# Exchanging one query and one key projection between two slots of an attention iteration

**Profiler page.** How to read it: one execution, slowest core, us unless ns; L and a number is a source line. 1 busy time by engine, 2 the same in 40 slices (tenths; PEclk the granted TensorE clock), 3 DMA queues, 4 the chain that set the end, 5 groups by cost and what they waited for, 6 DMA issues and landing times.

```text
span 1568.2 us, 45542 instructions
## 1 busy us (share of the span) xinstructions
PE 1542.6 (98%) x14030; PEld 1444.0 (92%) x14031; DVE 1179.0 (75%) x3734; ACT 1096.3 (70%) x3357; POOL 921.8 (59%) x1008
## 2 busy tenths in 40 slices
PE   8999999999999999999999999999999999999997
PEld 7999999999899999899999899988899999999996
DVE  4787777777787777787777777777788777777775
ACT  5777777677777677776777776767667667767764
POOL 3455656665665666665666565665365555555556
PEclk9999999999999999999999999999999999999999
DMA  6633222233222232222232222231799655555554
GB/s 214 162 92 94 74 74 83 88 105 94 74 74 81 87 108 89 79 74 81 81 114 83 85 74 78 83 99 64 253 250 239 126 85 89 85 86 89 85 85 61
DMA packets 123276, 161.65 MB, mean 103 GB/s; under 512 B 18208, under 2 KB 101280, under 8 KB 122976
## 3 DMA queue, kind: packets, MB, share of 16 engines
q1 hardware_dynamic: 77776, 105.59, 22.3%
q0 software_dynamic: 26816, 37.32, 13.7%
q10 hardware_dynamic: 18640, 18.19, 4.4%
HBM read 93.61 MB, written 67.44 MB: 103 GB/s over the span
## 4 chain that ended last, share of the span: by engine, by line
issue 42%; POOL 26%; DVE 8%; PE 8%; DMA 8%; DVEq 3%; ACT 2%; POOLq 2%; ACTq 1%; SPq 0%
DMA out<-stage_room,number 8%; POOL lists L680 7%; PE bank_a L1459 4%; DVE hid L1387 3%; POOL prob L687 3%; POOL xraw L698 3%; DVE stage_room L1404 3%; POOL stage_room L743 2%; POOL stage_room L739 2%; POOL xraw L700 2%; POOL mean_var L666 1%; DVEq L1399 1%; POOL rstd L666 1%; DVEq L1378 1%; POOL shifted L663 1%
## 5 line engine op out<-in xcount | busy, mean ns | idle before, releaser
L687 POOL TENSOR_TENSOR prob<-prob,inv 128x512 f32<-128x512 f32 x256 | 276.9, 1082 | 397.7 <-DVE inv L992 397.1
L809 ACT ACTIVATE prob<-bank_s,low 128x128 f32<-128x128 f32 x1024 | 362.5, 377 | 57.3 <-DVE low L987 57.2
L987 DVE TENSOR_REDUCE low<-bank_s 128x4 f32<-128x512 f32 x256 | 175.6, 686 | 121.2 <-PE bank_s L1477 121.1
L767 POOL DMA_INDIRECT out<-stage_room,number x142 | 230.4, 1622 | 54.1 <-issue 54.1
L802 ACT ACTIVATE probt<-bank_t 128x512 f32<-128x512 f32 x256 | 153.3, 599 | 109.0 <-PE bank_t L1466 109.0
L809 ACT ACTIVATION_READ_ACCUMULATOR prob<-bank_s,low 128x1 f32 x1024 | 222.0, 217 | 0.0
L1097 DVE SCALAR_TENSOR_TENSOR stage_room<-xin,wo_t 128x256 f32<-128x256 f32 x480 | 201.2, 476 | 0.0
L921 ACT ACTIVATE hidt_h<-hid 128x512 fp32r<-128x512 f32 x142 | 89.7, 632 | 129.6 <-DVE hid L1387 127.8
L837 ACT ACTIVATE ot_h<-bank_v 128x512 fp32r<-128x512 f32 x128 | 77.4, 604 | 140.8 <-PE bank_v L1492 140.7
L1466 PE MATMUL bank_t<-ident,prob 128*128 128x128 f32 x1024 | 161.8, 281 | 4.4 <-POOL prob L687 3.5
L1459 PE MATMUL bank_a<-xt_l,wq_h 128*128 128x256 f32 x512 | 151.2, 295 | 3.0 <-DVE xt_l L1067 3.0
(11 more groups left out here) (235 smaller groups left out, 4778.6 us busy)
## 6 DMA issues: line engine op xcount, KB each, us to landing
stage_room<-lists ACTq DMA_DIRECT2D x67, 265.0 KB, 2.9
halves<-stage_room SPq DMA_DIRECT2D x32, 512.0 KB
homes<-halves SPq DMA_DIRECT2D x16, 1024.0 KB, 6.8
xin<-in_x SPq DMA_DIRECT2D x32, 256.0 KB, 2.8
xraw<-in_x_t SPq DMA_DIRECT2D x32, 256.0 KB, 2.9
stage_room<-in_x SPq DMA_DIRECT2D x32, 256.0 KB, 3.1
stage_room<-in_w SPq DMA_DIRECT2D x32, 256.0 KB, 4.0
out<-stage_room SPq DMA_DIRECT2D x32, 256.0 KB, 2.2
```

Source lines behind the costliest of these rows:

```text
L687: pool.tensor_tensor(prob[:, n % 4, :, :], prob[:, n % 4, :, :], wide(inv[:, n % 4, :], P), ALU.mult).then_inc(s_norm.sem, 1)
L767: pool.indirect_dma_start(out, bass.IndirectOffsetOnAxis(ap=number[:, u, b:b + 1], axis=0), ysum[:, u, b, :], None, compute_op=ALU.add).th ...
L809: e = act.activation(prob[:, n % 4, h, :], bank_s[n % 2][:, h * P:(h + 1) * P], ACT.Exp, bias=low[:, n % 4, h:h + 1], scale=-1.0, accum_ou ...
L987: dve.tensor_reduce(low[:, n % 4, :], bank_s[n % 2][:, :].rearrange("p (h k) -> p h k", h=4), AX.X, ALU.min).then_inc(s_low.sem, 1)
```

**Starting point.**

- median of three: 1569.98 us (1569.2 to 1571.42)
- profiled execution, its own time: 1569.98 us
- span of the profile: 1568.2 us
- mean granted clock of TensorE: 0.992
- TensorE matmul busy: 1542.6 us (98%)
- TensorE weight load busy: 1444.0 us (92%)
- VectorE busy: 1179.0 us (75%)
- ScalarE busy: 1096.3 us (70%)
- GpSimd busy: 921.8 us (59%)

**Task.**

```
x = x + _L0_xattn_ref(_layernorm(x, axis=-1), ctx_768, w_q, w_k, w_v, w_o, b_o)
x = x + _L0_ffn_ref(_layernorm(x, axis=-1), gate, W1, b1, W2, b2)

# _L0_xattn_ref, 64 batches, 128 tokens, 16 heads of 64
q = (x @ w_q).reshape(B, Sq, HEADS, DIM_HEAD).transpose(0, 2, 1, 3)
k = (context @ w_k).reshape(B, Skv, HEADS, DIM_HEAD).transpose(0, 2, 1, 3)
v = (context @ w_v).reshape(B, Skv, HEADS, DIM_HEAD).transpose(0, 2, 1, 3)
sim = jnp.einsum('bhid,bhjd->bhij', q, k) * SCALE
attn = jax.nn.softmax(sim, axis=-1)
out = jnp.einsum('bhij,bhjd->bhid', attn, v)
out = out.transpose(0, 2, 1, 3).reshape(B, Sq, INNER)
return out @ w_o + b_o
```

**Change tried.**

`k00` moves from slot 6 to slot 5 and `q01` from slot 5 to slot 6; they exchange their banks as well. The order of these four projections on TensorE, and of their copies on ScalarE, is then q00, k00, q01, k01 instead of q00, q01, k00, k01. Both lists of signals (`A_EVENTS`, `HI_EVENTS`) follow from `A_SLOTS`. VectorE's order is the same.

```diff
--- before.py
+++ after.py
@@ -117,8 +117,8 @@
         [("k11", CUR), ("q11", CUR)],
         [("o1", FROM0)],
         [("v10", CUR), ("v11", CUR)],
-        [("q00", NEXT), ("q01", NEXT)],
-        [("k00", NEXT), ("k01", NEXT)],
+        [("q00", NEXT), ("k00", NEXT)],
+        [("q01", NEXT), ("k01", NEXT)],
         [("v00", NEXT), ("f0", BOTH), ("v01", NEXT)],
     ]
 
@@ -140,7 +140,7 @@
     A_BANKS = 4
 
     BANK_OF = {"q10": 0, "k10": 1, "o0": 2, "k11": 3, "q11": 0, "o1": 1, "v10": 2, "v11": 3,
-               "q00": 0, "q01": 1, "k00": 2, "k01": 3, "v00": 1, "f0": 0, "v01": 2}
+               "q00": 0, "k00": 1, "q01": 2, "k01": 3, "v00": 1, "f0": 0, "v01": 2}
     HI_EVENTS = [e for e in A_EVENTS if e[0][0] in "qk"]
     DONE_EVENTS = [e for e in A_EVENTS if e[0][0] not in "qk"]
     UNITS = [(f"u{n}", CUR) for n in range(8)]
```

**Effect.** The edit cost 0.98% of the run time.

The changed kernel takes 1584.57 us (median of six, 1583.7 to 1585.94), the kernel before 1569.43 us (median of six in all). The ratio is 1.0098, with a 95% interval of 1.0085 to 1.0111: 15.1 us or 1% slower. The mean granted clock of TensorE was 0.996 in the profiled execution, 0.992 in that of the kernel before, so the clock is not the cause.

The account below looks back on a forecast made before the run. The prediction took TensorE, busy 98% of the span, to bound the attention. It put 31 times 0.40 us, 12.4 us, plus up to 1.4 us in the first iteration, on the change: 1582.5 us, range 1575 to 1588 us.

Parts of the forecast that it names:

- the restart: At k00 in slot 5: signal and restart of weight load and matmul after the wait, estimated at 0.1 to 0.2 us.
- the wait and its size up to the release: At k00 in slot 5: due at 553.25 us, context's low part ends at 553.50, so at least 0.25 us waiting.
- the lag: k00's lateness in each iteration, 0.35 to 0.45 us, said to return about 31 times as VectorE's part moves with TensorE.
- how far k00 moved: Slots 5 and 6: the first use of the context's low part was said to come 1.44 us earlier.
- The first iteration: At the start: k00 meets the preparation of its weights earlier, which may lose up to 1.4 us more.
- the rest is neutral: Copies out keep lengths and places; slot 6 grows by the 0.24 us by which slot 5 shrinks.
- The strongest counter-argument: Behind slot 5: small hidden TensorE waits take up the stall, ScalarE is released more evenly; time about 1567 us.

**Why the prediction was right, and what it had missed.**

**The cause.** The change brings the first k projection, k00, to a place where it is due before VectorE has written the low part of the context that it reads. VectorE ends this low part 0.27 us after TensorE is ready for k00, and with the restart TensorE loses 0.48 us in each iteration. The waits of the changed kernel show it 31 times and the period grew by 0.47 us; 31 times 0.47 is 14.6 of the 15.1 us measured. With the low part written one VectorE instruction later the period grew by another 0.59 us and the time to 1606.4 us, so the wait sets the period. With this low part and the minimum behind it both moved ahead of one copy on VectorE, the changed order took 1569.3 us, like the kernel before.

**Right: the wait and its size up to the release.** The prediction was a loss of 12.4 us, 31 iterations of 0.40 us, by this wait. It read from the trace of before that the low part ends at 553.50 us where k00 would be due at 553.25, 0.25 us late; measured 0.27 us. It said that the lag would come back in each of 31 iterations, since VectorE's part moves with TensorE; the period shows that.

**Wrong, without weight in the sum: how far k00 moved.** The prediction said that the first use of the context's low part moves ahead by 1.44 us, the time of q01's twelve matmuls. Between the two places stand the values, the scores and the transposes as well: k00's first matmul starts 6.89 us behind the low part of x in the kernel before and was due at 2.83 in slot 5, 4.06 us earlier. The lag of 0.25 us was read from the due time itself and does not use the 1.44.

**Mis-sized: the restart.** It put 0.1 to 0.2 us on the signal and the restart, 0.40 us in all; measured were 0.14 us from the end of VectorE's instruction to the first matmul and 0.07 us more until the second, 0.21 us, 0.48 in all. In the changed kernel k00's weight load starts 0.11 us behind the end of the low part and 0.03 us ahead of its matmul; where k00 doesn't wait, the load starts 0.11 us ahead (519.37 for 519.48), so here it was not done in advance while TensorE waited. 31 times the missing 0.08 us is 2.5 us, nearly all of the 2.7 us that the forecast loss of 12.4 us lacks of the measured 15.1 us. The first iteration, on which up to 1.4 us were put, shows a new wait of 1.2 us for k00's weights, but no such loss can be told from the rest of the start; the version with both VectorE instructions moved has this wait at 2.4 us and is no slower than the kernel before.

**Incomplete: "the rest is neutral".** The change takes two matmuls out of slot 5 and puts two more into slot 6. The prediction let slot 6 grow by the 0.24 us by which slot 5 shrinks, and called the sum zero. In the changed kernel that sum holds, but only because k00's wait, 0.48 us, is longer than the 0.24 us: it hides a second gate. The scores of slot 6 wait for ScalarE's exponentials of unit 5, and these for the minimum that VectorE takes of it; in the kernel before the scores started with about 0.01 us to spare. They can't start earlier because slot 5 has got shorter, so the 0.24 us gained in slot 5 would be lost there while slot 6 stays longer. With k00's wait taken away (VectorE writes the context's low part ahead of its copy of v11) the kernel still took 1581.7 us, and TensorE waited 0.36 us for the exponentials in each iteration. About 0.12 us of that come from the later end of the exponentials in that version; the kernel before, with the same exchange, took 1572.0 us, 3.0 us more than without. With both moved ahead of the copy of v11, the low part and the minimum that the exponentials need, the changed order took 1569.3 us, like the kernel before (ratio 1.0001). The same move in the old order gave 1569.4 us.

**The strongest counter-argument had the sign wrong.** It said that small hidden waits behind slot 5 might take up the stall. There is such a gate behind slot 5, but it stood at its edge: it takes up nothing from a late TensorE, and costs time to an early one, as the 1581.7 us show.

**Two gates, one cost.** The two waits are in a row and don't add up: the loss is 15.1 us with both as they are, 12.7 us with the first removed by an edit that tightens the second a little, and nothing with both removed. Calling the 15 us "k00's wait" names what TensorE waits for in the changed kernel; it doesn't say what its removal is worth. The edit that removed it gave back 2.4 us by the medians and about 3.4 us by the period (34.20 to 34.09 us, 31 times), but that edit also made the exponentials late. In the changed kernel the exponentials end 5.23 us behind the start of the low part of x, the usual delay behind this release is 0.15 us, and the scores start at 5.62: the second gate would let them start 0.24 us earlier. By this estimate the removal alone would be worth about 7 us (31 times 0.24 us); no run made it. The order, the new banks together with it, and the other lengths of the slots cost nothing once both gates are out of the way, as the 1569.3 us show. The new banks without the new order do: 1586.7 us, by a wait of v00 for k00's copy out that the changed kernel doesn't have.

**What to carry to other kernels.**

When work is moved between slots of an engine that never idles, compare for each moved piece the end of its operands with its new due time, and do the same for the pieces whose cover becomes shorter: a start that follows its release by no more than the usual delay has no margin, though no wait is shown. Before saying what a wait costs, look for the next gate behind it; here the edit that removed the only wait repeated in each iteration gave back 2.4 of 15.1 us, in part because it delayed the next gate by 0.12 us. So look also at what else a remedy moves. The remedy was cheap, as both gates hung on one VectorE instruction, the copy of v11, and no wait for it appeared when it was put behind them.

**What the runs showed that I had not expected.**

- A wait of TensorE in a stream of weight loads and matmuls cost 0.48 us where the profile's idle time says 0.25 us; the rest is the overlap of the pipelined matmuls, 0.16 us, and the slower second matmul, 0.07 us.
- The margin of the kernel before at the scores of slot 6 was about 0.01 us, in an engine order where VectorE has a quarter of its time free: 0.11 us on the end of the exponentials cost 3.0 us of the whole.
- A change of two bank numbers alone cost 17.7 us, more than the whole change, by 0.57 us for each iteration (period 583.1 / 17 = 34.30 us), where the wait shown is 0.30 us.
